# A vision tower with top-k experts: the limit of a removal computed by GpSimd instead of ScalarE

## The chip, the core and the metric

One core of one Trainium2 chip runs the whole program. The metric is the device time of one execution in microseconds; the kernel before took 16,899.77 us (median of 3 runs, 16,895.98 to 16,912.85).

## The reference, cut to what matters

Sixty-four images of 3x224x224 are cut into 14x14 patches and projected to 192 features; with the class token there are 197 tokens an image, 12,608 in all. A linear attention (no softmax) is added, then a feed-forward part with 16 experts. Each expert ranks the features of each token, takes the 96 highest of 192 in order, gathers the token's features at these places, weights them by a softmax, and puts them through a small gated MLP:

```python
pe = jax.nn.softmax(posembed @ pos_w + pos_b, axis=-1)
y = _moe_mlp(hidden_states, sg_w, su_w, sd_w)
for i in range(E):                                   # E = 16
    gate_feature = hidden_states * pe[i] @ gate_w + gate_b
    gate_weight, gate_idx = jax.lax.top_k(gate_feature, K)   # K = 96 of 192
    gate_weight = jax.nn.softmax(gate_weight, axis=-1)
    gathered = jnp.take_along_axis(hidden_states, gate_idx, axis=-1)
    y = y + _moe_mlp(gathered * gate_weight, eg_w[i], eu_w[i], ed_w[i])
...
return jax.nn.silu(yn @ m1_w + m1_b) @ m2_w + m2_b   # yn: layer norm of y
```

The order of equal values matters: of equal features the one at the lower place comes first.

## The kernel before, in words

The tokens are worked on in 99 tiles of 128 rows. One loop (`phase_b`) runs over k, and in step k three tiles are in work: tile k is sorted, tile k - 1 gathered and put through its experts, tile k - 2 finished. While k is below 62 the step also computes one of the remaining 62 images (embedding, attention), whose rows later tiles use. The loop body holds two steps.

**Sorting** is VectorE's. For each pair of experts there are 12 rounds; a round finds the eight highest of 192 (`max`, L1587), their places (`max_index`, L1592), and puts a very low number over them (`match_replace`, L1606). Eight pairs times 12 rounds make 96 VectorE steps a tile, in the order of the list `ORDER`: runs of four rounds of one pair, the four streams in turn. In 16 places of a tile (`KILLS`), after the last round of a run, the replacement is not VectorE's but is spread over two other engines, a **removal**:

- `compare` (ScalarE, in a round of `KILL_ROUNDS`: 2, 5, 7, 9, 11, 13, 15, 17, 27, 29 ... 41): two activations write `below`, the sign of the eighth value minus each feature (L1208); a third writes `limit`, (place of the eighth + 0.5) x HUGE / WIDE, two numbers a row (L1210), and signals `s_below`.
- `add_places` (GpSimd, one round later): `fate` = `below` + place / WIDE (L1434), signals `s_fate`.
- `decide` (ScalarE, two rounds after `compare`): `fate` = relu(-HUGE x `fate` + `limit`) (L1217), two activations, signals `s_lost`.
- `apply` (GpSimd, in the same round as `decide`): `g` -= `fate` (L1442), signals `s_kill`, for which VectorE waits before the pair's next run (L1587).

**Gathering** is a ring of TensorE, ScalarE and GpSimd in 48 rounds a tile. In a round TensorE broadcasts the places (`pair`, L955, L956), ScalarE makes one-hot marks of them (`marks`, L1234), TensorE multiplies marks and features (`p_cand`, L968), ScalarE copies the product (`cand`, L1240), GpSimd multiplies it by a mask (`keep`, L1467), TensorE adds it into `acc` (L981), three rounds after the broadcast. The broadcast of a round waits for the marks of the one before. ScalarE evicts `acc` in rounds 19, 35 and at the end (`gat`, L1246). Around this, at rounds fixed by tables at the head of the file, lie the experts' hidden and down products (L1017, L1029; SiLU L1331, GpSimd's product L1462), the gates (L943, copied L1189), the softmax's exponentials (L1341), the split of indices into digits (GpSimd L1419, L1424, L1428), the mean of the normalisations (GpSimd L1473, L1519), the parts of an image (L1495), and the image's stages (L1065 is its embedding).

The order on every engine is written out: each engine executes its list in program order and waits on semaphores. In a round ScalarE's order is marks, copy of candidates, SiLU, eviction, exponentials, image stage, `decide`, `compare`, copies of gates. GpSimd's is image stage, split, `apply`, `add_places`, `keep`, normalise, `activate`.

## Time and profile before

| | |
|---|---|
| median of 3 runs | 16,899.77 us |
| the profiled execution | 16,896.78 us |
| its span | 16,895.0 us |
| mean granted TensorE clock | 0.965 |
| busy: PE, PEld, DVE, ACT, POOL | 90%, 53%, 95%, 82%, 73% |
| removals (L1210, L1434, L1442) | 1,584 of each |

PE is TensorE's matmul queue, PEld its weight loads, DVE VectorE, ACT ScalarE, POOL GpSimd. Busy shares are averages over two stages: steps with an image (to about 10,900 us) and steps without. Waits name the engine whose semaphore came last; idle time of an engine that no one waits for costs nothing.

### The profile page before, as it was taken

The numbers are of one execution on the slowest core, as the hardware profiler recorded it, in microseconds if no ns is written. First come the engines' busy times: TensorE is split into PE (matmuls) and PEld (weight loads), VectorE is DVE, ScalarE is ACT, GpSimd is POOL, SyncE is SP. The second block draws the span as 40 slices with busy tenths as digits, with TensorE's granted clock in tenths as the row PEclk, the third lists the DMA queues.
The fourth block names the chain that finished last, engine by engine and source line by source line (L and its number), as shares of the span: only waits on it lengthen the run. The fifth ranks groups of instructions, "written<-read, shape, count | busy, mean of one in ns | idle before, by whom it ended". The sixth has DMA issues, their size and how long they took to land.

```text
span 16895.0 us, 340565 instructions
## 1 busy us (share of the span) xinstructions
PE 15192.6 (90%) x67356; PEld 8887.7 (53%) x67356; DVE 15966.7 (95%) x86346; ACT 13933.4 (82%) x29645; POOL 12258.6 (73%) x12350
## 2 busy tenths in 40 slices
PE   5999999999999999999999999999898898988988
PEld 2555555555555555555555555555454555545545
DVE  7999999999999999999999999999999999999996
ACT  4888888888888888888888888888888888888887
POOL 3777777777777777777777777777777777777776
PEclk7999999999999999999999999999999999999999
DMA  1000010100000000000000000000000000000000
GB/s 42 20 21 19 19 23 19 22 20 21 20 21 19 23 19 20 21 19 22 20 22 20 21 20 22 16 14 14 15 15 15 14 15 15 15 15 14 15 15 13
DMA packets 751081, 318.60 MB, mean 19 GB/s; under 512 B 583939, under 2 KB 663779, under 8 KB 748323
## 3 DMA queue, kind: packets, MB, share of 16 engines
q1 hardware_dynamic: 748515, 291.90, 8.1%
q14 instruction: 1873, 15.34, 0.3%
q8 instruction: 693, 11.35, 0.3%
HBM read 91.69 MB, written 44.14 MB: 8 GB/s over the span
## 4 chain that ended last, share of the span: by engine, by line
DVE 34%; ACT 26%; PE 24%; issue 12%; DMA 1%; POOL 1%; ACTq 1%; SPq 1%; DVEq 0%; POOLq 0%; another core or an unknown queue 0%
DVE idx L1592 13%; DVE w L1587 11%; DVE g L1606 10%; ACT marks L1234 7%; PE acc L981 6%; ACT cand L1240 5%; PE p_cand L968 4%; ACT fate L1217 3%; PE p_misc L1065 2%; PE p_h L1017 2%; ACT below L1208 2%; PE pair L955 2%; PE p_y L1029 2%; PE p_misc L943 1%; PE pair L956 1%
## 5 line engine op out<-in xcount | busy, mean ns | idle before, releaser
L1467 POOL TENSOR_TENSOR cand<-marks,cand 128x512 f32<-128x512 bf16 x4728 | 5503.7, 1164 | 1701.3 <-ACT cand L1240 1683.2
L1592 DVE FIND_INDEX8 idx<-w,g 128x8 uint16<-128x192 f32 x19008 | 6457.3, 352 | 0.0
L1587 DVE MAX8 w<-g 128x8 f32<-128x192 f32 x19008 | 5782.2, 346 | 343.3 <-POOL g L1442 343.2
L1234 ACT ACTIVATE marks<-pair,slot_bias 128x1024 bf16<-128x1024 f32 x4728 | 5231.8, 1107 | 968.5 <-PE pair L956 967.7
L981 PE MATMUL acc<-cand,gather 128*128 128x512 f32 x9456 | 4899.9, 602 | 358.1 <-ACT gat L1246 340.0
L1606 DVE MATCH_REPLACE8 g<-w,g 128x192 f32<-128x192 f32 x14256 | 4777.6, 343 | 0.0
L968 PE MATMUL p_cand<-marks,xbd 128*128 128x512 bf16 x14184 | 3925.7, 386 | 0.0
L1240 ACT ACTIVATE cand<-p_cand 128x512 f32<-128x512 f32 x4728 | 2793.7, 591 | 73.7 <-PE p_cand L968 73.2
L1442 POOL TENSOR_TENSOR g<-g,fate 128x384 f32<-128x384 f32 x1584 | 1581.7, 999 | 1546.6 <-ACT fate L1217 1542.7
L955 PE MATMUL pair<-terms,pick 128*128 128x512 bf16 x4728 | 1842.0, 390 | 803.4 <-ACT marks L1234 662.6
L981 PEld LDWEIGHTS acc<-cand,gather 128*128 128x128 f32 x9456 | 1779.5, 192 | 1190.7 <-ACT gat L1246 437.8
L968 PEld LDWEIGHTS p_cand<-marks,xbd 128*128 128x128 bf16 x14184 | 1398.5, 99 | 1737.6 <-issue 118.8
L1017 PEld LDWEIGHTS p_h<-gwt,w_gu 96*96 96x96 f32 x12672 | 1547.8, 165 | 887.0 <-issue 505.9
L1017 PE MATMUL p_h<-gwt,w_gu 96*96 96x128 f32 x12672 | 1696.3, 277 | 161.7 <-ACT act L1332 148.0
L956 PE MATMUL pair<-terms,pick 128*128 128x512 bf16 x4728 | 1826.4, 386 | 0.0
L1434 POOL TENSOR_TENSOR fate<-below,place 128x384 f32<-128x384 bf16 x1584 | 1455.4, 919 | 190.9 <-ACT limit L1210 182.5
L1029 PEld LDWEIGHTS p_y<-w_dn,act 96*128 96x128 f32 x6336 | 1124.8, 191 | 766.6 <-issue 644.9
L1208 ACT ACTIVATE below<-g,w 128x192 bf16<-128x192 f32 x3168 | 1266.0, 447 | 147.0 <-DVE idx L1592 28.4
L1592 DVE MATCH_VALUE_LOAD idx<-w,g 128x8 f32 x19008 | 1382.2, 73 | 0.0
L1217 ACT ACTIVATE fate<-fate,limit 128x192 f32<-128x192 f32 x3168 | 1270.1, 457 | 134.9 <-POOL fate L1434 134.7
L1462 POOL TENSOR_TENSOR act<-act 96x256 f32<-96x256 f32 x1782 | 1296.4, 728 | 43.6 <-ACT act L1332 37.6
L955 PEld LDWEIGHTS pair<-terms,pick 128*128 128x128 bf16 x4728 | 458.2, 97 | 1635.8 <-ACT marks L1234 1284.6
(161 smaller groups left out, 17222.7 us busy)
## 6 DMA issues: line engine op xcount, KB each, us to landing
terms<-digits SPq DMA_DIRECT2D x594, 128.0 KB, 2.3
terms<-squares SPq DMA_DIRECT2D x594, 128.0 KB, 2.4
xbd<-parts_scratch SPq DMA_DIRECT2D x4752, 3.0 KB
patches_b<-in_patches SPq DMA_DIRECT2D x62, 591.0 KB, 4.1
xin<-x_scratch SPq DMA_DIRECT2D x100, 96.0 KB, 1.9
xsh<-x_scratch SPq DMA_DIRECT2D x99, 96.0 KB, 2.0
h1t<-h_scratch SPq DMA_DIRECT2D x99, 96.0 KB, 2.0
out_rows<-res SPq DMA_DIRECT2D x99, 96.0 KB, 1.9
```

Of the source, the lines that this page charges most:

```text
L955: nc.tensor.matmul(pair[:, 0, :], pick[:, grp, :], terms[c][:, half, 0, :], start=True, stop=True)
L956: nc.tensor.matmul(pair[:, 1, :], pick[:, grp, :], terms[c][:, half, 1, :], start=True, stop=True)\
L968: mm = nc.tensor.matmul(p_cand[:, u % 2, :], xbd[:, m, u % n].rearrange("p a b -> p (a b)"), marks[u % RING][:, 0, :], start=m == 0, stop= ...
L981: nc.tensor.matmul(acc[:, :], gather[:, first:first + 128], cand[u % DEEP][:], start=grp == 0, stop=grp == last).then_inc(s_acc, 1)
L1017: mm = nc.tensor.matmul(p_h[0:HALF, m * 128:(m + 1) * 128], w_gu[:, e, m * HALF:(m + 1) * HALF], gwt[(e // BATCH) % 2][:, e % BATCH, :], s ...
L1217: op = nc.scalar.activation(fate[:, i, :], fate[:, i, :], ACT.Relu, scale=-HUGE, bias=limit[:, i:i + 1])
L1234: nc.scalar.activation(marks[u % RING][:], pair[:], ACT.Relu, bias=slot_bias[:], scale=-1.0).then_inc(s_hot, 1)
L1240: nc.scalar.activation(cand[u % DEEP][:], p_cand[:, u % 2, :], ACT.Copy).then_inc(s_cs, 1)
L1467: nc.gpsimd.tensor_tensor(cand[u % DEEP][:], marks[u % RING][:, 1, :], cand[u % DEEP][:], ALU.mult).then_inc(s_kept, 1)
L1587: nc.vector.max(tops[i], feats[i]).then_inc(s_sort, 1)
L1592: op = nc.vector.max_index(idx[:, 2 * pair + i, 8 * r:8 * r + 8], tops[i], feats[i])
L1606: nc.vector.match_replace(feats[i], tops[i], feats[i], LOWEST).then_inc(s_sort, 1)
```

## The change

The third activation of `compare` goes, and with it the tile `half_place` that held its bias. GpSimd computes `limit` from the same place, (place + 0.5) x HUGE / WIDE, by a tensor_scalar with two constants in front of its sum in `add_places`, after both waits; a semaphore instruction stands between the waits and it. `s_below` is signalled by the second of the two activations that are left, and `s_fate` as before by the sum, behind the new instruction.

```diff
-        half_place = sb("half_place", [128, 1])
...
-                    nc.vector.memset(half_place[:], 0.5 * HUGE / WIDE)
...
                     for i in range(2):
-                        nc.scalar.activation(below[:, i, :], g[:, 2 * pair + i, :], ACT.Sign, scale=-1.0,
-                                             bias=w[parity][:, 2 * pair + i, 8 * r + 7:8 * r + 8])
-                    nc.scalar.activation(limit[:], idx[:, 2 * pair:2 * pair + 2, 8 * r + 7], ACT.Identity,
-                                         scale=HUGE / WIDE, bias=half_place[:]).then_inc(s_below, 1)
+                        op = nc.scalar.activation(below[:, i, :], g[:, 2 * pair + i, :], ACT.Sign, scale=-1.0,
+                                                  bias=w[parity][:, 2 * pair + i, 8 * r + 7:8 * r + 8])
+                    op.then_inc(s_below, 1)
...
                     def add_places(n):
 
+                        pair, r = KILLS[n]
                         wait(pool, s_kill, n)
                         pool.wait_ge(s_below, len(KILLS) * k + n + 1)
+                        pool.sem_inc(s_held, 1)
+                        nc.gpsimd.tensor_scalar(limit[:], idx[:, 2 * pair:2 * pair + 2, 8 * r + 7], 0.5, HUGE / WIDE,
+                                                ALU.add, ALU.mult)
                         nc.gpsimd.tensor_tensor(fate[:], below[:], place[:].unsqueeze(1).to_broadcast([128, 2, D]),
                                                 ALU.add).then_inc(s_fate, 1)
```

## Rows read from the trace of the kernel before

**Rows 1.** The page of the whole run: busy time, share of the span, instructions.

```profile
PE 15192.6 (90%) x67356; PEld 8887.7 (53%) x67356; DVE 15966.7 (95%) x86346; ACT 13933.4 (82%) x29645; POOL 12258.6 (73%) x12350
```

**Rows 2.** Chain of waits by line, 5000 to 9000 us, then 11400 to 16700 us.

```profile
by line: issue 17.7%; ACT marks L1234 11.8%; PE acc L981 9.4%; ACT cand L1240 8.7%; PE p_cand L968 5.6%; ACT fate L1217 4.8%; PE p_misc L1065 3.3%; ACT below L1208 2.8%; PE p_h L1017 2.5%; PE pair L955 2.3%; PE p_y L1029 2.2%; PE pair L956 
...
by line: DVE idx L1592 37.2%; DVE w L1587 29.4%; DVE g L1606 28.1%; issue 2.1%; ACT marks L1234 0.4%; ACT w L1341 0.4%; ACT cand L1240 0.2%; POOL cand L1467 0.2%; POOL act L1462 0.1%; POOL fate L1434 0.1%; POOL squares L1419 0.1%; ACT below
```

**Rows 3.** Windows: stretch, PE, PEld, DVE, ACT, POOL busy (instructions), clock, DMA, GB/s.

```profile
5000.00:9000.00 4000.00, 3660.52 (x16438) 2184.76 (x16437) 3756.91 (x20301) 3341.10 (x7194) 2951.10 (x3032) 0.98 0.09 21
11400.00:14000.00 2600.00, 2330.81 (x10219) 1314.09 (x10217) 2571.50 (x13943) 2187.65 (x4563) 1913.79 (x1859) 0.96 0.07 15
...
8186.80:8220.10 33.30, 27.51 (x116) 14.79 (x116) 22.31 (x122) 31.04 (x79) 20.36 (x22) 0.94 0.08 20
8220.10:8253.60 33.50, 31.60 (x149) 19.22 (x147) 31.05 (x169) 32.02 (x68) 31.62 (x32) 1.00 0.09 23
...
8276.10:8309.60 33.50, 30.60 (x144) 18.26 (x143) 33.50 (x183) 33.04 (x70) 30.06 (x33) 1.00 0.03 8
8309.60:8345.80 36.20, 35.95 (x153) 20.27 (x153) 35.97 (x196) 28.43 (x55) 28.08 (x31) 1.00 0.20 46
```

**Rows 4.** What VectorE waited for: us, times, longest; two windows as rows 2.

```profile
DVE w L1587 <- POOL g L1442: 126.7, 84, 4.1
...
DVE w L1587 <- POOL g L1442: 3.1, 5, 1.3
```

**Rows 5.** ScalarE's timeline around one removal: start us, us.

```profile
8248.40 0.80 ACT L1208 ACTIVATE below<-g,w 128x192 bf16<-128x192 f32 x2
8249.11 0.28 ACT L1210 ACTIVATE limit<-idx,half_place 128x2 f32<-128x2 uint16 x1
8249.29 1.09 ACT L1234 ACTIVATE marks<-pair,slot_bias 128x1024 bf16<-128x1024 f32 x1
```

**Rows 6.** Waits in one tile, one window after another, from 8186.8 us.

```profile
PE pair L955 <- ACT marks L1234: 3.3, 3, 2.4
...
ACT marks L1234 <- PE pair L956: 1.9, 2, 1.6
...
ACT fate L1217 <- POOL fate L1434: 1.0, 1, 1.0
...
PE acc L981 <- ACT gat L1246: 2.0, 1, 2.0
...
PE acc L981 <- ACT gat L1246: 1.6, 1, 1.6
...
ACT g L1189 <- PE p_misc L943: 3.1, 2, 1.8
```

**Rows 7.** GpSimd's timeline where a short or a two-constant operation runs.

```profile
8225.85 1.94 POOL L1424 TENSOR_SCALAR squares<-squares 128x512 f32<-128x512 f32 x1
8227.87 0.92 POOL L1434 TENSOR_TENSOR fate<-below,place 128x384 f32<-128x384 bf16 x1
...
8266.58 1.16 POOL L1467 TENSOR_TENSOR cand<-marks,cand 128x512 f32<-128x512 bf16 x1 [1.26 <-ACT cand L1240]
8267.83 0.24 POOL L1519 TENSOR_SCALAR ynmu<-ysum 128x1 f32<-128x1 f32 x1
...
8302.75 1.37 POOL L1495 TENSOR_SCALAR parts_b<-x_i 99x192 bf16<-99x192 f32 x2
8304.07 0.93 POOL L1434 TENSOR_TENSOR fate<-below,place 128x384 f32<-128x384 bf16 x1
```

**Rows 8.** VectorE's lines, 8199.8 to 8205.7 us, then 8234.7 to 8240.6; then GpSimd's timeline.

```profile
L1587 DVE MAX8 w<-g 128x8 f32<-128x192 f32 x8 | 2.4, 340 | 0.0
...
L1587 DVE MAX8 w<-g 128x8 f32<-128x192 f32 x7 | 2.2, 345 | 0.0
...
8198.33 1.16 POOL L1467 TENSOR_TENSOR cand<-marks,cand 128x512 f32<-128x512 bf16 x1 [1.11 <-ACT cand L1240]
8205.82 0.99 POOL L1442 TENSOR_TENSOR g<-g,fate 128x384 f32<-128x384 f32 x1 [6.33 <-ACT fate L1217]
```

## The prediction

> **What bounds the kernel now.** I read the page's busy shares, the chain of waits, the windows, the waits and the timelines, in this order. The shares name VectorE, 15,967 of 16,895 us busy [rows 1], but the chain says that this holds for one stage only. Between 11,400 and 16,700 us, where no image is embedded, 95% of the chain is VectorE's three sort operations; between 5,000 and 9,000 us, where a tile carries an image, it runs through ScalarE, TensorE and "issue", and ScalarE's removal lines (below 2.8%, fate 4.8%) are on it [rows 2]. The windows say the same: VectorE is busy for 2,571.5 of 2,600 us (98.9%) without images, and for 3,757 of 4,000 us (93.9%) with them [rows 3]; of its 243 idle us there, 127 wait for a removal's last step, against 3.1 us in 5,300 us without images [rows 4]. So a shorter removal on ScalarE can pay only in the tiles with images: 62, of which the first two run without part of their work; I count 60.
>
> One such tile shows which engine leads in each part of it. The stretches are cut at ScalarE's long idle times; the five removals of rounds 9 to 17 fall in 8,220.1 to 8,253.6 us, for example [rows 3]. ScalarE is busy for 31.04 of 33.3 us, 32.02 of 33.5, 33.04 of 33.5 and 28.43 of 36.2. TensorE is almost as full, and in the last of the four it is full: 35.95 of 36.2. GpSimd, 73% busy on the whole, is at 31.62 of 33.5 us in the second, which leaves 1.88 us. This is a ring with little slack: what one engine gets back, another must be able to follow.
>
> **What is removed.** ScalarE loses the third activation of each removal, 16 a tile, 1,584 in all. Its bar is 0.28 us, but the next activation starts 0.18 us after it (8,249.11 to 8,249.29) [rows 5]. The other removals of the tile show 0.18 or 0.19 between the same two starts; I take 0.187. Fully on the path it is 16 x 0.187 = 3.0 us a tile.
>
> Of a ScalarE activation, the Trainium skill (Perfetto Trace Analysis, Optimizing Scalar/DVE Operations) says that about 93 ns on SBUF is engine time and that a profiled bar is about twice as long. By that price instead of the row's 0.187 us the saving of each removal would be half, and so would what the forecast takes from ScalarE; the row decides.
>
> **What is added.** GpSimd gets a tensor_scalar on 128x2 in front of its sum, with a semaphore instruction ahead of it (nothing busy in the profile). The nearest row is the 128x1 one with a constant: it starts 8,267.83, 0.09 us after the operation ahead ends, and takes 0.24 us. Another with two constants ends at 8,227.79 and the sum behind it starts at 8,227.87, 0.08 us later. Plain neighbours overlap instead: two tensor_scalars of 0.7 us start 8,302.75, bar 1.37, and the sum starts at 8,304.07, 0.05 us before that bar ends [rows 7]. So the addition is 0.24 - 0.05 = 0.19 us if it nests like the last, and 0.24 + 0.09 + 0.08 + 0.04 (the overlap lost) = 0.45 us if it behaves like those with constants other than zero, which it has. I take 0.45, the nearer form, and keep 0.19. The memset of half_place runs once, before the loop, beside loads: nothing, at most its 0.2 us or so.
>
> The removal's own latency: the sum waited for the third activation, so it may start 0.187 us earlier, and starts 0.45 - 0.04 us later for the operation in front: +0.2 us per removal where nothing else holds it. Queued behind on GpSimd are the round's product for the candidates, that of the hidden block and the application of the removal; waiting for them are TensorE (accumulate, down), ScalarE (fate) and VectorE (the next run of the pair). SP issues nothing differently, no DMA moves.
>
> **The sum, stretch by stretch** [rows 3, 6].
> - 8,186.8 to 8,220.1: three removals (rounds 2, 5, 7), ScalarE-bound. TensorE waits 3.3 us there for marks, far over 3 x 0.187 = 0.56. GpSimd is idle for 13 of 33 us. All of it counts: -0.56.
> - 8,220.1 to 8,253.6: the removal of round 9 is ahead of a wait of ScalarE for GpSimd's sum (1.0 us), so GpSimd leads, and that sum comes 0.45 us later. Behind it, the removals of rounds 11 to 17 give ScalarE 4 x 0.187 = 0.75 back before it evicts at round 19, for which TensorE idles 2.0 us. But GpSimd needs 4 x 0.45 = 1.8 us more in the same time, as much as its 1.88 us of idle time, part of which lies before and after these removals. Ends: -0.4 (0.19 us per addition: +0.19 - 0.56, the first of the four lost) and +0.8 (nothing of the delay is recovered, TensorE waits for late products). I take 0: 0.45 lost at the wait, slightly more recovered, the rest given to GpSimd.
> - The next 22.5 us hold no removal: TensorE leads, nothing changes.
> - 8,276.1 to 8,309.6: four removals (rounds 27 to 33) ahead of the eviction of round 35, for which TensorE idles 1.6 us. GpSimd has 3.4 us idle against 5 x 0.45 = 2.3. 4 x 0.187 = 0.75, less 0.1 for marks that TensorE delivers with next to nothing to spare: -0.65. The fifth, behind the eviction, runs into a wait for TensorE: nothing.
> - 8,309.6 to 8,345.8: three removals; TensorE is full and ScalarE waits for it 3.1 us (gates). Ends 0 and -0.5; I take -0.1.
>
> Sum: -0.56 + 0 - 0.65 - 0.1 = -1.3 us a tile, x 60 = -78 us. Without images VectorE sets the pace and its waits for removals are 3.1 us in all [rows 4]: 0, with a few us either way for the +0.2 us. The profiled execution took 16,896.8 us, its span 16,895.0; less 78 that is 16,819. The median of the runs is 3 us above the profiled one, so 16,822.
>
> **Rivals.**
> A. TensorE takes it all. For: it is the fullest engine of the ring by the windows, and in the second stretch its idle time is the 2.0 us before one eviction and nothing else (31.60 busy of 33.5). Against: its waits for evictions and marks. If about half of the first stretch's 0.56 us counts and nothing else, 0.3 us a tile: 16,880.
> B. Every activation removed is on the path. For: the chain passes through the removals' lines. Against: the full TensorE of the last stretch, the wait for GpSimd. 15 x 0.187 = 2.8 us, x 60 = 168: 16,732.
> C. Slower, by GpSimd in rounds 9 to 17. If an addition costs 0.6 us there (a strided 16-bit column, a wait more ahead of it) and none of the four is recovered, the stretch gets 4 x 0.6 = 2.4 us longer, against 1.3 gained elsewhere: +1.1 x 60 = 66, so 16,966. The point from which it decides: at 1.3 / 4 = 0.33 us each the gain elsewhere is gone if all of the delay is on the path; with ScalarE's 0.75 us recovered, (1.3 + 0.75) / 4 = 0.51 us. For: only 1.88 us of idle time [rows 3]. Against: the eviction waits for ScalarE, not for GpSimd, and TensorE had 2.0 us to spare at it [rows 6].
> D. The added operations slow VectorE where it is the bound: 37 tiles x 16 x 0.24 = 142 us if each blocks it once: 17,042. Against: VectorE's MAX8 takes 340 ns while GpSimd is idle for 6 us and 345 ns where GpSimd is full [rows 8]. The Trainium skill's GPSIMD Engine Reference (Key points) says that GpSimd shares its SBUF interfaces with VectorE and contends with two-input or two-port instructions. By that rule this rival could occur; the trace shows nothing of that size for these sorts.
> E. The change doesn't do what it says: the same work under another order; same value, 16,900. The diff leaves little room.
>
> **How the numbers follow.** Forecast 0.50, A 0.22, B 0.08, a nearly even trade in which GpSimd's delay eats what the other stretches give (16,890) 0.09, C 0.07, D 0.03, E 0.01. About 0.2% (34 us) is what a measurement can tell from no change, so faster is below 16,866. Forecast and B lie there but for the forecast's upper tail: 0.56. A, the even trade, E and that tail: 0.34. C and D: 0.10. The forecast's own range, by its bounds (-0.56 - 0.4 - 0.75 - 0.5 = -2.2, and -0.56 + 0.8 - 0.65 - 0 = -0.4 us a tile), is 16,768 to 16,876. The range 16,755 to 16,905 takes in A and the even trade, and leaves out B, C and D, 0.18.
>
> **What would show it.** Right: line 1210's activation gone, 0.187 us a removal less between ScalarE's second "below" and what follows; a tensor_scalar of 0.24 us on GpSimd, 0.4 to 0.45 us of its time with the gaps; ScalarE's wait for the sum in round 11 longer than 1.0 us; TensorE's waits for evictions (2.0 and 1.6 us) and marks shorter; a tile with an image 1.3 us shorter on average; the stage without images unchanged within 5 us. Wrong: image tiles of the same length with ScalarE idle for as much more before marks (A); ScalarE waiting for the sum at several removals of a tile and TensorE for GpSimd's products (C); MAX8 longer and the stage without images longer (D).

## The result, and the profile after

The changed kernel takes 16,703.75 us (median of 4 runs, 16,703.31 to 16,704.08) against 16,897.88 us before on the same chip: a ratio of 0.9887, 95% interval 0.9875 to 0.9899, or 194 us less. The forecast was 16,822 us with a range of 16,755 to 16,905. The direction was right, the size was off by 2.5 times, and the time lies below the range. The profiled execution took 16,704.08 us, its span 16,702.3 us.

The page after, answering [rows 1]; the second line is the sort's first operation (busy us, mean ns of one), the third a queue that carries instructions (packets, MB):

```profile
PE 15000.8 (90%) x66115; PEld 8869.3 (53%) x67356; DVE 15945.6 (95%) x86345; ACT 13673.9 (82%) x28061; POOL 12478.0 (75%) x13934
...
q8 instruction: 693, 11.35, 0.3%
...
L1588 DVE MAX8 w<-g 128x8 f32<-128x192 f32 x19008 | 5768.9, 344 | 243.8 <-POOL g L1443 243.7
```

ScalarE has 1,584 instructions fewer, GpSimd 1,584 more for 12,478.0 - 12,258.6 = 219.4 us, 0.14 us each by this difference of two busy times. The weight loads are as many as before; the fall in PE's own count is records missing from the trace. MAX8 takes 344 ns on average, 346 before.

The windows after, 5,000 to 9,000 us (tiles with images) and 11,400 to 14,000 us (without), columns as in [rows 3]:

```profile
5000.00:9000.00 4000.00, 3687.66 (x16435) 2226.61 (x16743) 3814.61 (x20647) 3344.72 (x6962) 3054.86 (x3463) 0.98 0.09 21
11400.00:14000.00 2600.00, 2304.11 (x10042) 1310.22 (x10236) 2572.19 (x13948) 2147.53 (x4299) 1952.71 (x2117) 0.97 0.07 15
```

In the same 4,000 us VectorE does 20,647 instructions instead of 20,301, 1.7% more; without images 13,948 instead of 13,943. So the time came from the tiles with images. Counted by tile: those with k from 2 to 61 are 193 us shorter in all, those without images 2 us.

The chain of waits after, 5,000 to 9,000 us [rows 2]:

```profile
by line: DVE idx L1593 16.8%; DVE w L1588 13.3%; DVE g L1607 12.8%; issue 12.7%; PE acc L979 5.5%; PE p_cand L966 3.4%; ACT marks L1231 3.0%; ACT cand L1237 3.0%; PE p_misc L1063 2.1%; POOL cand L1468 1.6%; PE pair L954 1.5%; PE p_misc L941
```

It had led through ScalarE and TensorE; now 43% of it is VectorE's sort, and the removal's lines on ScalarE (fate, below) are not among those printed. The waits after, same window (us in all, times, longest), the last line from 11,400 to 16,700 us [rows 4, 6]:

```profile
DVE w L1588 <- POOL g L1443: 96.8, 84, 2.4
...
PE acc L979 <- ACT gat L1243: 73.5, 48, 1.5
...
ACT fate L1214 <- POOL fate L1435: 27.2, 24, 1.1
```

```profile
DVE w L1588 <- POOL g L1443: 1.0, 2, 0.9
```

and two of them before:

```profile
PE acc L981 <- ACT gat L1246: 84.3, 47, 2.0
...
ACT fate L1217 <- POOL fate L1434: 21.9, 23, 1.0
```

VectorE waits 96.8 us for removals instead of 126.7. TensorE's longest wait for an eviction is 1.5 us instead of 2.0; that half of a microsecond comes up again below. ScalarE's wait for the sum in round 11 is 0.1 to 0.2 us longer, not 0.4.

**Where the time went, step by step.** ScalarE makes marks 48 times a tile, so the start of one to the start of the next is a clock for the tile. I took these steps for tiles 4 to 59, even and odd ones apart (the loop body holds two tiles, so each parity has its own copy of the code; a tile has the number under which it is gathered, one less than k), and subtracted the changed kernel's means from those of before. A step has the number of the marks that end it. "Edge" is the step behind the loop's back edge (round 0 to 1, even tiles) and the one ahead of it (47 to 48, odd tiles). Rounds not shown did not move.

| saved, us a tile (even / odd) | 1-7 | 7-9 | 9-19 | 19-21 | 27-35 | 35-42 | edge | tile |
|---|---|---|---|---|---|---|---|---|
| the change | 0.37 / 0.39 | -0.01 / 2.02 | 0.43 / 0.67 | 0.54 / 0.90 | 0.64 / 0.64 | 0.13 / 0.18 | -0.82 / 0.53 | 1.3 / 5.3 |

Three things of different kind are in this row.

*The plain saving.* Steps 3, 6, 10, 16, 18, 28, 30, 32 and 34 are each 0.18 to 0.19 us shorter in both parities (step 10 by 0.29 us in odd tiles): one activation of ScalarE. With what rounds 35 to 42 leave and 0.05 to 0.15 us at round 20 this is 0.38 + 0.43 + 0.10 + 0.64 + 0.16 = 1.7 us a tile (the 0.24 us more of odd tiles in 9-19 belongs to the next item, as runs below show).

*A late transfer, in odd tiles only.* In round 7 ScalarE overwrites a tile of digits (L1200 before, L1198 after) and must wait until four DMAs of 128 KB that read the previous ones have landed. The DMA view of tile 43 over the 8 us from marks 5 + 2.0 us on, before, then after (busy share in 40 slices, GB/s, queues, issues with their median to landing):

```profile
DMA  0000000000399888798799710000000000000000
GB/s 0 0 0 0 0 0 0 0 0 0 102 215 205 205 215 195 185 246 195 174 287 225 174 41 0 0 20 10 10 0 0 0 0 0 0 0 0 0 0 0
...
q8 instruction: 1, 0.02, 0.9%
...
terms<-squares SPq DMA_DIRECT2D x2, 128.0 KB, 3.0
```

```profile
DMA  0001000000399798799689710020000000000000
GB/s 0 0 0 41 0 0 0 0 0 0 102 225 205 185 246 184 195 225 215 164 215 256 164 41 0 0 82 0 0 0 0 0 0 0 0 0 0 0 0 0
...
q8 instruction: 1, 0.02, 0.7%
...
terms<-squares SPq DMA_DIRECT2D x2, 128.0 KB, 2.3
```

The issues and the data's shape are the same. In both, one packet of 16 KB of queue 8 (kind: instruction) falls into the window. Before, it starts among the last packets of the transfer (the 287 GB/s slice), and a few packets of the transfer trail behind it at 10 to 20 GB/s; after, it starts 1 us later, when the transfer is through (the 82 GB/s slice). The single packets in the trace show it in each of the 28 odd tiles from 4 to 59: before, the fetch starts 2.0 to 2.9 us behind the first data packet, and exactly four data packets of 2 KB start only as it ends, so that the last one starts 3.6 to 4.5 us behind the first; after, it starts 2.6 to 3.8 us behind the first, and the last data packet starts at 2.6 us in every one. In even tiles the fetch comes at 3.8 us or later in both kernels. That these four are the share of one of the sixteen DMA engines, held up by the fetch, is my reading; the trace does not name the engine. The two ranges of the start touch, so the start alone does not say which transfer is late. To landing it is 3.0 us instead of 2.3 in tile 43. ScalarE's timeline shows what hangs on it, before:

```profile
7691.95 1.12 ACT L1234 ACTIVATE marks<-pair,slot_bias 128x1024 bf16<-128x1024 f32 x1
7694.04 0.63 ACT L1200 ACTIVATE digits<-idx 128x512 bf16<-128x512 uint16 x1 [0.97 <-DMA terms<-squares]
```

and after:

```profile
7555.90 1.12 ACT L1231 ACTIVATE marks<-pair,slot_bias 128x1024 bf16<-128x1024 f32 x1
7556.89 0.65 ACT L1198 ACTIVATE digits<-idx 128x512 bf16<-128x512 uint16 x1
```

From 5,000 to 9,000 us this wait was 14.3 us in 11 times and is 2.8 us in 12. The late transfer is worth 2.02 + 0.24 us an odd tile, 1.1 us on average. The step gains more than the wait itself, since `decide` and the application of the removal stand behind it, and VectorE waited 2.7 us for that application in tile 43.

*TensorE's clock.* The step from marks 20 to marks 21 took either 3.88 us or 5.0 to 5.6 us before; the long form came in 32% of the even tiles and 54% of the odd ones. After, it never comes. TensorE's timeline in tile 47 before, where it comes:

```profile
8418.58 0.81 PE L968 MATMUL p_cand<-marks,xbd 128*128 128x512 bf16 x3
8421.40 1.13 PE L981 MATMUL acc<-cand,gather 128*128 128x512 f32 x2 [2.00 <-ACT gat L1246]
8422.36 0.38 PE L955 MATMUL pair<-terms,pick 128*128 128x512 bf16 x1
8422.57 0.53 PE L956 MATMUL pair<-terms,pick 128*128 128x512 bf16 x1
8422.89 1.49 PE L968 MATMUL p_cand<-marks,xbd 128*128 128x512 bf16 x3
8424.17 1.91 PE L981 MATMUL acc<-cand,gather 128*128 128x512 f32 x2
```

and windows of steps 20 and 21 (the clock is the column after POOL's), then of the same two steps in the same tile after, step 21 first:

```profile
8419.26:8423.14 3.88, 1.88 (x6) 0.74 (x6) 3.88 (x23) 2.77 (x7) 3.44 (x5) 0.94 0.00 0
8423.14:8428.56 5.42, 5.42 (x16) 2.81 (x15) 5.42 (x29) 2.14 (x3) 3.44 (x3) 0.73 0.00 2
```

```profile
8273.79:8277.67 3.88, 3.88 (x16) 2.20 (x15) 3.88 (x23) 2.03 (x4) 3.68 (x4) 1.00 0.00 0
8270.05:8273.79 3.74, 2.16 (x7) 0.78 (x7) 3.74 (x21) 2.77 (x7) 3.74 (x6) 1.00 0.00 0
```

TensorE idled 2.00 us for the eviction of round 19; then the granted clock of the next 5.42 us is 0.73, a mix of full (2.4 GHz) and half (1.2 GHz), and three matmuls of `p_cand` span 1.49 us instead of 0.81, two of `acc` 1.91 instead of 1.02. After, the idle time is 1.5 us and the clock stays at 1.00. The long wait alone does not bring the drop: before, TensorE waits 2.00 us there in each of the 56 tiles, also in those that keep the clock. This is worth 0.49 us an even tile and 0.75 us an odd one, 0.6 on average.

The edge takes 0.15 us a tile back; what moves its two steps was not tried. Together 1.7 + 1.1 + 0.6 - 0.15 = 3.3 us a tile, times 60 is 198 us, against 193 measured by tile lengths.

### The profile page after: what moved, and what is told of

It is laid out like the page before. It is cut to its first block, busy times and chain, and to the rows that moved or that the text cites. A ratio compares the mean times of both kernels' runs of the same rounds, so it can differ in the third digit from the quotient of the medians.

```text
span 16702.3 us, 340832 instructions
## 1 busy us (share of the span) xinstructions
PE 15000.8 (90%) x66115; PEld 8869.3 (53%) x67356; DVE 15945.6 (95%) x86345; ACT 13673.9 (82%) x28061; POOL 12478.0 (75%) x13934
## 3 DMA queue, kind: packets, MB, share of 16 engines
q14 instruction: 1892, 15.49, 0.3%
q8 instruction: 693, 11.35, 0.3%
## 4 chain that ended last, share of the span: by engine, by line
DVE 61%; PE 14%; ACT 9%; issue 9%; POOL 6%; ACTq 0%; POOLq 0%; DVEq 0%; DMA 0%; SPq 0%; another core or an unknown queue 0%
DVE idx L1593 24%; DVE w L1588 19%; DVE g L1607 18%; PE acc L979 4%; PE p_cand L966 2%; ACT marks L1231 2%; ACT cand L1237 2%; PE p_misc L1063 1%; PE p_misc L941 1%; POOL cand L1468 1%; PE pair L954 1%; POOL act L1463 1%; POOL fate L1435 1%; PE p_h L1015 1%; ACT fate L1214 1%
## 5 line engine op out<-in xcount | busy, mean ns | idle before, releaser
L966 PE MATMUL p_cand<-marks,xbd 128*128 128x512 bf16 x14028 | 3867.7, 383 | 8.7
L954 PE MATMUL pair<-terms,pick 128*128 128x512 bf16 x4665 | 1784.2, 382 | 259.7 <-ACT marks L1231 147.0
L953 PE MATMUL pair<-terms,pick 128*128 128x512 bf16 x3706 | 1429.0, 386 | 610.9 <-ACT marks L1231 526.2
L1027 PE MATMUL p_y<-w_dn,act 96*128 96x192 f32 x6336 | 1293.7, 325 | 2.7 <-POOL act L1463 2.7
```

What stands on the lines that cost most here:

```text
L954: nc.tensor.matmul(pair[:, 1, :], pick[:, grp, :], terms[c][:, half, 1, :], start=True, stop=True)\
L966: mm = nc.tensor.matmul(p_cand[:, u % 2, :], xbd[:, m, u % n].rearrange("p a b -> p (a b)"), marks[u % RING][:, 0, :], start=m == 0, stop= ...
L1027: mm = nc.tensor.matmul(p_y[:, 0:D], act_s[b % 2][:, 0, f * 128:(f + 1) * 128], wd, start=b == 0 and f == 0, stop=b == BLOCKS - 1 and f == 1)
```

## The experiments

My theory after the comparison: (1) the plain saving is ScalarE's 0.187 us wherever it leads; (2) the late transfer is a chance meeting of the transfer with a fetch of TensorE's program; (3) the half-speed matmuls come with a wait that the change cut from 2.0 to 1.5 us. Rivals: GpSimd's part does harm or good of its own; the length of ScalarE's program moved the fetch; the clock and the transfer are one effect. All of them are timed beside the kernel before on the same chip.

**The two halves of the change.** First, ScalarE's half alone:

```diff
-                    nc.scalar.activation(limit[:], idx[:, 2 * pair:2 * pair + 2, 8 * r + 7], ACT.Identity,
-                                         scale=HUGE / WIDE, bias=half_place[:]).then_inc(s_below, 1)
+                    op.then_inc(s_below, 1)
...
+                    nc.vector.memset(limit[:], HUGE / 4)
```

> ScalarE's half alone: the third activation is gone and GpSimd adds nothing; limit is set once to a constant, so the places of equal values are not told apart. Theory 1 (the activation was on the ring's path, GpSimd's addition costs 0.15 us each and little of it is on the path): ratio to before 0.987 to 0.989, 0 to 25 us faster than the changed kernel's 16,704. Theory 2 (most of the gain over 1.4 to 1.9 us a tile is chance in the timing: a fetch of code beside the transfer of terms in every second tile, and TensorE's clock after the eviction of round 19): the first part stays, the chance part can come or go, so anywhere from 0.988 to 0.994; the trace tells which by the wait of float_index for its transfer (1.3 us in odd tiles before, none in the changed kernel) and by the step from marks 20 to 21 (5.4 or 3.9 us).

16,695.22 us, ratio 0.9879 (0.9863 to 0.9896). This kernel leaves out the place of the eighth value, so its result is not the reference's; the order of the work is the same. Then GpSimd's half alone, with ScalarE's third activation kept but sent to a spare tile:

```diff
+        spare = sb("spare", [128, 2])
...
-                    nc.scalar.activation(limit[:], idx[:, 2 * pair:2 * pair + 2, 8 * r + 7], ACT.Identity,
+                    nc.scalar.activation(spare[:], idx[:, 2 * pair:2 * pair + 2, 8 * r + 7], ACT.Identity,
...
+                        pool.sem_inc(s_held, 1)
+                        nc.gpsimd.tensor_scalar(limit[:], idx[:, 2 * pair:2 * pair + 2, 8 * r + 7], 0.5, HUGE / WIDE,
+                                                ALU.add, ALU.mult)
```

> GpSimd's half alone: its operation is added and computes limit, ScalarE keeps its third activation, writing a tile that nobody reads. Theory 1: a tile with an image gets 0 to 0.3 us longer, 0 to 18 us in all, ratio 1.000 to 1.001. Rival (GpSimd's time is dear, as forecast with 0.45 us each): 0.4 to 1.3 us a tile, 24 to 80 us, ratio 1.0015 to 1.005. Theory 2 adds that the wait for the transfer of terms may vanish here too, since the code and its timing differ: then up to 1.3 us in every second tile less, 0.9975 to 1.000.

16,909.91 us, 1.0010 (1.0001 to 1.0020). So the gain is all ScalarE's, and GpSimd's part alone costs 16 us beside the kernel before of the same call (16,894.13); where ScalarE's activation is gone (the changed kernel beside ScalarE's half), it can't be told from nothing, as the two intervals overlap. The long form of step 20 to 21 came in 57% and 64% of its tiles, which cost 0.42 and 0.18 us a tile (rounds 19 to 21), more than rounds 9 to 19 lost (0.12 and 0.06 us). The share of this form is not a steady figure, though: the 256-control below, whose work is that of before, shows 21% and 39% against 32% and 54%.

**The length of ScalarE's program.** In the changed kernel one semaphore instruction of ScalarE stands where the activation was:

```diff
+                    act.sem_inc(s_slot, 1)
```

> The changed kernel with one semaphore instruction on ScalarE in the place of the activation, so that ScalarE's program keeps nearly the length that it had before. If the length of ScalarE's program sets when code is fetched beside the terms, part of the gain goes (up to 1.6 us in every second tile, about 48 us slower than the changed kernel: 16,750). If it is the activation's time alone, it stays within 10 us of 16,704, but for 16 x 0.02 to 0.04 us a tile of issue time, at most 40 us.

16,699.97 us, 0.9882 (0.9865 to 0.9898), every step as after the change. Neither the late transfer nor the clock comes back, so it is not the number of ScalarE's instructions that counts, but the time they take. Queue 8 carries 693 packets as before and after; queue 14, the other one of this kind, goes from 1,873 before and 1,892 after to 1,920.

**Half of the removals each.** The change for the eight removals of rounds 2 to 17, and for the eight of rounds 27 to 41:

```diff
+                    if not n < 8:        # n >= 8 in the other kernel
+                        op = nc.scalar.activation(limit[:], idx[:, 2 * pair:2 * pair + 2, 8 * r + 7], ACT.Identity,
+                                                  scale=HUGE / WIDE, bias=half_place[:])
...
+                        if n < 8:
+                            pool.sem_inc(s_held, 1)
+                            nc.gpsimd.tensor_scalar(limit[:], idx[:, 2 * pair:2 * pair + 2, 8 * r + 7], 0.5,
+                                                    HUGE / WIDE, ALU.add, ALU.mult)
```

> The change for the eight removals of rounds 2 to 17 alone. Theory: the plain steps of 0.19 us give 0.8 us a tile here; TensorE idles less before the accumulation behind the eviction of round 19 and its clock never falls there (0.62 us a tile), and the late transfer of terms goes (1.0 us a tile), less 0.15: 2.2 us a tile, 60 tiles, -135: 16,760. If the wait for the transfer comes from elsewhere: 16,820.

> The change for the eight removals of rounds 27 to 41 alone. Theory: only the plain steps of 0.19 us in rounds 28 to 34, 0.75 us a tile, 45 us: 16,850; marks 20 to 21 still take 5.4 us in four to five of ten tiles, and the transfer of terms is still late in odd tiles.

16,798.60 us, 0.9944 (0.9927 to 0.9960), and 16,808.18 us, 0.9953 (0.9937 to 0.9970). Both expectations missed (16,760 and 16,850), in opposite directions and for one reason: I had tied the late transfer to the removals just ahead of it. The first half saves the plain steps of rounds 3 to 18 and every half-speed matmul, but the transfer stays late. The second half saves the plain steps of rounds 28 to 42, keeps the half-speed matmuls (a long form in 32% and 46%; in odd tiles the drop begins in part a step earlier, and a granted clock below 1 behind the wait comes in 71% of them), and the transfer is no longer late, although nothing ahead of it in the tile has changed. The DMA view of the same stretch of tile 43, first half, then second half:

```profile
DMA  0000000000499798898699610000000000000000
...
q8 instruction: 1, 0.02, 0.9%
...
terms<-squares SPq DMA_DIRECT2D x2, 128.0 KB, 3.1
```

```profile
DMA  3000000000499698898699710000000000000000
...
q8 instruction: 1, 0.02, 0.9%
...
terms<-squares SPq DMA_DIRECT2D x2, 128.0 KB, 2.3
```

With the second half changed, the packet of queue 8 comes 4 us earlier than before in tile 43, 2 us ahead of the transfer (the "3" at the left). But tile 43 is one of only four odd tiles in which it does. In the other 24 it comes 2.6 to 3.6 us behind the transfer's first packet, when the transfer is through, as in the changed kernel. Tile 45 of this kernel, over the same stretch:

```profile
DMA  0000000000499798998799710002000000000000
...
terms<-squares SPq DMA_DIRECT2D x2, 128.0 KB, 2.3
```

With the first half changed, the fetch starts 1.9 to 2.8 us behind the first data packet in all 28 odd tiles, and all 28 transfers are late. So the clock and the transfer are two effects, each with its own half of the change. All steps of the kernels beside each other:

| saved, us (even / odd) | 1-7 | 7-9 | 9-19 | 19-21 | 27-35 | 35-42 | edge | tile |
|---|---|---|---|---|---|---|---|---|
| ScalarE's half | 0.31 / 0.39 | -0.01 / 1.97 | 0.56 / 0.79 | 0.54 / 0.90 | 0.64 / 0.64 | 0.13 / 0.18 | -0.94 / 0.59 | 1.2 / 5.5 |
| GpSimd's half | -0.05 / 0.02 | 0.00 / -0.01 | -0.12 / -0.06 | -0.42 / -0.18 | 0.02 / 0.02 | 0.00 / 0.00 | -0.58 / 0.47 | -1.1 / 0.3 |
| rounds 2 to 17 | 0.34 / 0.39 | 0.00 / 0.25 | 0.44 / 0.44 | 0.54 / 0.90 | 0.02 / 0.02 | 0.00 / 0.00 | -0.08 / -0.04 | 1.3 / 2.0 |
| rounds 27 to 41 | -0.04 / 0.00 | -0.11 / 1.88 | 0.00 / 0.24 | 0.00 / -0.30 | 0.63 / 0.63 | 0.17 / 0.17 | 0.03 / 0.12 | 0.7 / 2.7 |
| before, 64 ahead | 0.02 / 0.00 | -0.52 / 1.88 | -0.21 / 0.23 | -0.30 / -0.18 | 0.00 / 0.00 | 0.00 / 0.00 | 4.12 / 0.47 | 3.1 / 2.4 |
| before, 256 ahead | -0.01 / 0.00 | 0.02 / 0.22 | 0.00 / 0.10 | 0.18 / 0.24 | 0.00 / 0.00 | 0.00 / 0.00 | 0.11 / 0.15 | 0.3 / 0.7 |
| before, activation twice | -0.38 / -0.38 | -0.02 / 1.70 | -0.74 / -0.51 | -1.08 / -0.06 | -0.74 / -0.74 | -0.55 / -0.61 | 0.72 / -0.41 | -2.8 / -1.0 |
| after, GpSimd's op three times | 0.32 / 0.39 | -0.14 / 1.99 | -0.48 / -0.25 | 0.54 / 0.90 | 0.64 / 0.64 | -0.24 / -0.19 | 0.22 / 0.25 | 0.9 / 3.7 |

**Only the place of TensorE's code.** The kernel before, with 64 semaphore instructions of TensorE executed once, ahead of its loop; and with 256 as the control: if a block of 16 KB holds 256 instructions, every block then ends at the same instruction of the loop as before:

```diff
+                for _ in range(64):      # 256 in the control
+                    pe.sem_inc(s_pad, 1)
                 transposes(-1, first=True)
```

> The kernel before, with 64 semaphore instructions on TensorE ahead of the loop (they cost some 2 us once): TensorE's code in the loop lies 64 instructions further on, so its blocks of 16 KB are fetched at other moments. If the fetch beside the transfer of terms is TensorE's and costs 1.3 to 1.6 us in odd tiles: 40 to 50 us faster than before, 16,850, no wait of float_index for terms in odd tiles. If the fetch isn't what makes that transfer late, or isn't TensorE's: within 10 us of before, the wait unchanged.

> Control: the kernel before with 256 semaphore instructions ahead of TensorE's loop, 16 KB of code at 64 bytes each, one whole block as the trace shows them on queue 8. If it is the position within a block that counts, all is as before, but for some 8 us of the instructions themselves: 16,890 to 16,915, the late transfer in odd tiles and the long embedding in even ones back. If any shift helps, or the delay itself, some 16,750.

16,747.78 us, 0.9910 (0.9893 to 0.9926), and 16,922.99 us, 1.0022 (1.0013 to 1.0032). Nothing of the work changes. With 64 the transfer in odd tiles is on time (2.11 us saved in rounds 7 to 19) and, which I had not looked for and why 16,850 was missed by 100 us, the first step of even tiles is 4.1 us shorter; the half-speed matmuls of step 20 to 21 stay (50% and 46%). In even tiles the fetch now falls on the transfer: 12 of 28 are late, and rounds 7 to 19 lose 0.73 us. With 256 the slow steps are back: all 28 transfers of odd tiles are late. The control is slower than the 16,890 to 16,915 that I expected because its instructions put off the first tile by 38 us, not 8; the tiles with images are not slower than before. In tile 43, counting TensorE's weight loads and its semaphore and register instructions from the tile's first marks, the fetch of queue 8 comes at the 129th before and in the control, and at the 75th with 64 more ahead. This shows that queue 8 fetches TensorE's program and that, at an unchanged pace, where its 16 KB blocks end decides whether the transfer is late. The Trainium skill's Runtime: NRT & Kernel Launch (Instruction fetch mechanics) says that a sequencer streams its program by a DMA queue of its own in blocks of 16 KiB, 256 instructions. The trace agrees (11.35 MB / 693 = 16.4 KB, and the period of 256). The Trainium skill's Runtime: NRT & Kernel Launch (Instruction fetch mechanics) calls the cost of crossing a block mostly hidden; here it was 2 us in every odd tile before, by the transfer that it met.

**The other direction.** The kernel before with the third activation issued twice:

```diff
+                    nc.scalar.activation(spare[:], idx[:, 2 * pair:2 * pair + 2, 8 * r + 7], ACT.Identity,
+                                         scale=HUGE / WIDE, bias=half_place[:])
```

> The kernel before with ScalarE's third activation of a removal done twice (the first into a tile that nobody reads). The opposite direction of the change: the plain steps of 0.19 us add up to 1.5 to 1.6 us a tile, and TensorE idles longer ahead of the accumulation behind the eviction of round 19, so that its clock falls there in every tile and marks 20 to 21 always take 5.4 us, not in 0.32 and 0.54 of the tiles (0.85 us a tile). Together 2.4 us x 60 = 145 us: 17,040, and 60 us less or more by the late transfer. If the clock has nothing to do with it, 0.32 and 0.54 stay and it is 16,985.

17,022.73 us, 1.0068 (1.0051 to 1.0085). It loses 0.19 us at each of the steps at which the change gives it, and at more: 0.38, 0.74 (even tiles), 0.74 and 0.55 to 0.61 us in the four plain stretches, 2.4 us a tile where I had expected 1.5 to 1.6.

The expectation for the clock failed. I had expected TensorE's wait to get longer and the drop to come in every tile. The wait is what it was, 2.0 us at longest (5,000 to 9,000 us):

```profile
PE acc L982 <- ACT gat L1249: 85.7, 46, 2.0
```

A granted clock below 1 follows this wait in 96% of the even tiles and 57% of the odd ones, against 32% and 54% before. So with the same wait the share can be anything between the 21% of the control and 96%, and what decides in a single tile stays open.

Here too the late transfer is gone (1.70 us saved): it depends on a coincidence that any change of pace can end, in either direction. The last stretch is dearer by this than the change made it cheaper (0.6 against 0.15), which fits an activation that had found room beside TensorE before; that was not tried by itself.

**What if GpSimd's operation had cost what I took?** The changed kernel with the operation issued three times:

```diff
-                        nc.gpsimd.tensor_scalar(limit[:], idx[:, 2 * pair:2 * pair + 2, 8 * r + 7], 0.5, HUGE / WIDE,
-                                                ALU.add, ALU.mult)
+                        for dst in (spare[0], spare[1], limit):
+                            nc.gpsimd.tensor_scalar(dst[:], idx[:, 2 * pair:2 * pair + 2, 8 * r + 7], 0.5,
+                                                    HUGE / WIDE, ALU.add, ALU.mult)
```

> The changed kernel with GpSimd's new operation issued three times for each removal: two more, of the same form and size, that write spare columns, ahead of the one that writes the limit. At the 0.15 us of GpSimd's queue that the trace of the changed kernel shows for one, this puts the gates' ready time 0.30 us later for each removal, and GpSimd spends 0.45 us on all three, which is the price that the prediction took for one. Theory (the price was too high, and about half of it would be on the path in the rounds in which VectorE waits for the gates): the steps of rounds 9 to 17 become up to 0.3 us longer each where GpSimd ends last, the late transfer of the terms and the half-speed matmuls of round 20 stay away, and the time is 16,722 to 16,760 us. Rival C (GpSimd's part is on the path in full in rounds 2 to 19): 16 x 0.30 = 4.8 us at most a tile, and at least 0.3 x 4 rounds x 60 = 72 us, so 16,776 us or more. Rival off the path: 16,704 us, within 0.1%.

16,784.97 us (four runs, 16,770.65 to 16,790.70), 0.9930 (0.9913 to 0.9947): 81 us more than the changed kernel, above the 16,722 to 16,760 that I had expected and just above the 16,776 from which rival C began: where GpSimd ends last, its time is on the path in full. Its page and the group of the spare writes, 5,000 to 9,000 us:

```profile
PE 15184.6 (91%) x67356; PEld 8820.2 (53%) x67356; DVE 15952.0 (95%) x86345; ACT 13690.9 (82%) x28061; POOL 12949.1 (77%) x17102
```

```profile
L1435 POOL TENSOR_SCALAR spare<-idx 128x2 f32<-128x2 uint16 x752 | 128.5, 189 | 47.1 <-ACT below L1207 45.2
```

(12,949.1 - 12,478.0) / 3,168 = 0.149 us each: the price is confirmed. Rounds 9 to 19 get 0.91 us longer, 0.26 to 0.31 us at each of rounds 12, 14 and 19, and round 41 0.37 us: four removals in which GpSimd ends last and the two operations more, 0.30 us, count in full.

**A better version.** The changed kernel with 64, 96 and 48 instructions ahead of TensorE's loop, as in the diff above:

> The changed kernel with the 64 semaphore instructions on TensorE ahead of the loop. Theory (where TensorE's code is cut into fetched blocks decides two losses of its own: a hole in the embedding of even tiles, after which it runs at the granted clock of 0.50, and the late transfer of terms): the even tiles get about 4 us shorter at their start, as in the kernel before with the same 64, less up to 1 us for a new collision in round 7: 16,704 - 30 x 3 to 4 = 16,585 to 16,615. Rival (the gain of the 64 instructions in the kernel before was the change's own gain by another way, and doesn't add): 16,690 to 16,710.

> The changed kernel with 96 semaphore instructions ahead of TensorE's loop. The short start of the even tiles stays as with 64, and the fetch that with 64 lies beside the transfer of terms in even tiles (30.8 us) comes some 32 instructions earlier, at 24 to 27 us, clear of it: 0.4 us a tile pair better, 12 us: 16,575. If another fetch now collides: up to 50 us slower than with 64.

> The same with 48. The fetch in even tiles comes some 16 instructions later than with 64, at 33 us, behind the transfer of terms, and in odd ones at about 20 us: 16,575. If the start of the even tiles is hit again (their embedding at the granted clock of 0.50): 16,700.

16,586.25 us, 0.9820 (0.9803 to 0.9836); 16,577.85 us, 0.9806 (0.9790 to 0.9822); 16,644.50 us, 0.9840 (0.9824 to 0.9857). With 96, 126 us less than the changed kernel, the best of all. 48 was expected at 16,575 and missed: the fetch of an even tile then falls on its own transfer of terms (rounds 7 to 9 are 1.27 us longer there; with 64 0.44 and with 96 0.25): 20 of 28 transfers of even tiles are late, and 21 of 28 of odd ones, by less. With all three the first step of even tiles is 3.9 to 4.2 us shorter than before and 4.7 to 5.0 us shorter than in the changed kernel; where this comes from is in the last section.

## Why the prediction was wrong

Two steps failed. The second stretch, rounds 9 to 19, stood in the sum with 0, because GpSimd's operation was priced at 0.45 us and ScalarE's gain was set against it; the operation costs 0.15 us and the stretch gives 0.43 us a tile. And the sum counted only ScalarE's and GpSimd's own time: it put at nothing ScalarE's wait for the transfer in round 7 and the clock behind TensorE's wait of 2.0 us, which the runs show at 1.1 and 0.6 us a tile. The last two came with the change by chance as far as the forecast goes.

**What was right.** GpSimd's and ScalarE's instruction counts (so rival E is out); the tiles without images (2 us in all, forecast 0); the stretch without removals (0); rounds 27 to 35 at 0.64 us (forecast 0.65); rounds 35 to 42 at 0.13 to 0.18 us (forecast 0.1), where removals gave and TensorE took back in turn; ScalarE's 0.187 us a piece, seen as 0.18 to 0.19 at nine steps and lost again at 0.19 in the doubled kernel. By the Trainium skill's figure of engine time (Perfetto Trace Analysis, Optimizing Scalar/DVE Operations) the saving would have been half; these steps show the row's value. VectorE's MAX8 is no longer than before, 344 ns against 346, and the stage without images no slower, so rival D is out; of the contention that the Trainium skill's GPSIMD Engine Reference (Key points) speaks of, the trace shows nothing for these sorts.

**The price of GpSimd's operation.** I took 0.45 us and kept 0.19 as the other end. It nests, as GpSimd's timeline after shows (start, us):

```profile
7553.08 1.16 POOL L1468 TENSOR_TENSOR cand<-marks,cand 128x512 f32<-128x512 bf16 x1 [0.35 <-ACT cand L1237]
7554.22 0.18 POOL L1433 TENSOR_SCALAR limit<-idx 128x2 f32<-128x2 uint16 x1
7554.37 0.91 POOL L1435 TENSOR_TENSOR fate<-below,place 128x384 f32<-128x384 bf16 x1
```

It starts 0.02 us before its predecessor ends, and the sum starts 0.03 us before it ends: 0.15 us. The gaps of [rows 7] that I read as the price of constants don't appear with these constants; what causes those gaps wasn't tried.

**The second stretch.** The forecast's 0 was wrong even at its own price. At 0.45 us the thrice issued operation makes rounds 9 to 19 0.48 us longer than before in even tiles; at 0.15 us they are 0.43 us shorter. I had let ScalarE's recovery pay for GpSimd's delay, though [rows 6] showed who waits. The low end, -0.4, was the true value. This stretch is worth 0.43 us a tile, 26 us of the 118 us missed. In the first stretch the removals of rounds 2 and 5 gave their 0.19 us each and that of round 7 nothing (step 8 of even tiles is unchanged), 0.38 instead of 0.56. With both, the plain part is 1.7 us where the sum had 1.3.

**What the sum did not have.** The late transfer (1.1 us a tile, 68 us) and TensorE's clock (0.6 us, 37 us) are not terms of the prediction. Both left traces in the kernel before that a mean hides: the wait of ScalarE for terms was in the list of waits, 1.7 us at longest; step 8 took 4.3 us in every even tile and 5.2 to 6.0 us in every odd one, which points at one copy of the code; and I used TensorE's 2.0 us at the eviction as slack to be shortened, without asking what the clock did behind it. For the clock, the first-half kernel shows that removals ahead of round 19 end it, and in none of the eight kernels that lack ScalarE's activation there does it appear, the one with GpSimd's operation three times included; there the wait is 1.5 to 1.6 us. In the six kernels that keep the activation the wait is 2.0 us and it appears in 21% to 96% of the tiles of one parity. No run changes this wait by itself, so that its length is what counts is argued and not shown. For the transfer, the 64 and 256 kernels show that the place of the code is enough to cause and cure it.

**Rivals.** A (16,880) is out: TensorE took back little and was itself relieved. B (16,732) came nearest by its number and is still wrong as a mechanism: 1.7 us a tile are 9 of the 16 activations, and the rest of the gain is of another kind. C's mechanism is real and its condition was not met: with the operation at 0.45 us the plain saving falls from 1.7 to 0.4 us a tile, so at C's 0.6 us it would, by my estimate from these two, have been gone; the two savings outside the sum stayed.

**Open.** Why the fetch of the odd tile moves when only rounds 27 to 41 are changed is not settled. It comes at another of TensorE's instructions then (the 109th in tile 43, the 136th in tile 45, the 129th in tile 43 before), and the last fetch of the even tile ahead moves too, so it depends on more than the code's position. No run here separates how far ahead of the engine the sequencer was. The Trainium skill's Runtime: NRT & Kernel Launch (Instruction fetch mechanics) says that the sequencer fetches the next block while the current one is executed, with which a fetch that moves with the pace would agree. What decides in which tiles the clock falls behind the same wait of 2.0 us is open too.

## What to carry to other kernels

Before summing what an edit gives back, split the steps of the kernel by copy of the loop body and look for those that take two values: such a step hangs on something that a small edit can tip for the whole kernel. Look at the step in all tiles before you explain it from one. Look at each long wait not only as slack, but for what the engine's clock does after it. Price a small operation by a neighbour of its own kind in the queue where it will stand, and where two prices are 0.3 us apart on an engine that others wait for, carry both through to the end instead of the dearer one.

## What the runs showed of the hardware that was not expected

**Where the loop jumps back, the next block of code can cost 4 to 5 us.** TensorE's timeline behind the back edge in the changed kernel (even tile 44), then with 96 instructions ahead of the loop:

```profile
7693.48 0.65 PE L1063 MATMUL p_misc<-wlin_b,patches_b 128*99 128x192 f32 x3
7696.21 3.04 PE L1063 MATMUL p_misc<-wlin_b,patches_b 128*99 128x192 f32 x9 [2.08 <-issue]
...
7700.06 4.16 PE L1063 MATMUL p_misc<-wlin_b,patches_b 128*98 128x192 f32 x12
```

```profile
7612.65 2.11 PE L1064 MATMUL p_misc<-wlin_b,patches_b 128*99 128x192 f32 x12
7614.69 0.56 PE L1065 MATMUL p_misc<-row_base,row_kind 2*99 2x192 f32 x2
7615.19 2.19 PE L1064 MATMUL p_misc<-wlin_b,patches_b 128*98 128x192 f32 x12
```

and the windows of these two stretches, the changed kernel first:

```profile
7697.97:7701.97 4.00, 4.00 (x12) 2.81 (x12) 4.00 (x23) 0.00 (x0) 0.00 (x0) 0.50 0.12 7
```

```profile
7615.86:7618.53 2.67, 2.67 (x16) 1.82 (x15) 2.67 (x16) 1.91 (x12) 0.00 (x0) 1.00 0.11 9
```

Both kernels idle 2.6 us at the edge itself. But in the changed kernel TensorE then stops again for 2.08 us after three matmuls of the embedding, waiting for nothing that the profile shows, and works through the rest at a granted clock of 0.50 (1.2 GHz); with the 96 there is no second stop, the clock is 1.00 (2.4 GHz), and twelve matmuls span 2.19 us instead of 4.16. In both, the trace has two packets of queue 8 here: at 7,690.29 and 7,693.52 us in the changed kernel, at 7,609.51 and 7,612.69 us with the 96. TensorE starts again 2.75 us and 2.70 us behind the first of them (at 7,693.04 and 7,612.21 us), and the second stop of the changed kernel ends 2.69 us behind the other, at 7,696.21. In tile 46 of the changed kernel the same two restarts come 2.90 and 2.38 us behind their packets. My reading is that the first block fetched behind the jump holds only its first few instructions, and that with the loop moved by 96 instructions it holds enough to cover the next fetch; for it speaks that a second stop of more than 1 us comes in all 28 even tiles (4 to 59) of the changed kernel and in 23 before, in none with 48, 64 or 96 instructions ahead, and in 24 with 256. The Trainium skill's Runtime: NRT & Kernel Launch (Instruction fetch mechanics) says that a taken branch to code outside the stored blocks waits for a fetch by DMA, and the trace agrees: in these two tiles TensorE restarts 2.4 to 2.9 us behind the start of a packet. The 64 to 96 instructions, executed once, gave 118 to 126 us, 0.7% of this kernel for nothing but an address.

**A block fetch beside a data transfer** of 512 KB makes it land 0.7 us later (3.0 instead of 2.3 us in tile 43), though the fetch is 16 KB. Over the 28 odd tiles before, the last data packet starts 3.6 to 4.5 us behind the first, against 2.6 us in all tiles of the changed kernel.
